# Routing in five batches into fixed regions per expert, with the scatter inside the first pass and one sequence projected ahead of the experts

**Trace summary.** One profiled execution on the slowest core, in us unless ns is written; L12 is line 12 of the kernel. 1 busy time (PEld: TensorE's weight loads), 2 busy tenths in 40 slices (PEclk: granted clock), 3 DMA queues, 4 the chain that ended last, 5 costly groups with the idle time before them and its releaser, 6 DMA issues.

```text
span 922.4 us, 17293 instructions
## 1 busy us (share of the span) xinstructions
PE 749.7 (81%) x4993; PEld 518.6 (56%) x4995; DVE 679.0 (74%) x1255; ACT 586.6 (64%) x1124; POOL 442.8 (48%) x525
## 2 busy tenths in 40 slices
PE   5555404764699879999999999999999999999984
PEld 4555303323477656666665666656666666666663
DVE  2799795662333279898888988979889898897863
ACT  3488500342455667868769687696876967768752
POOL 5233157771000066545656455464554546545554
PEclk9999997788699999999999999999999999999997
DMA  6399614435477631431514415234042240422410
GB/s 200 117 349 347 255 69 132 171 114 165 139 225 222 191 97 44 115 85 56 128 49 102 109 31 128 60 91 122 18 134 65 80 126 27 126 68 73 107 35 23
DMA packets 77588, 110.58 MB, mean 120 GB/s; under 512 B 10508, under 2 KB 58524, under 8 KB 77468
## 3 DMA queue, kind: packets, MB, share of 16 engines
q1 hardware_dynamic: 69392, 90.11, 32.8%
q0 software_dynamic: 6144, 16.79, 5.6%
q10 hardware_dynamic: 2020, 3.28, 1.4%
HBM read 65.45 MB, written 44.70 MB: 119 GB/s over the span
## 4 chain that ended last, share of the span: by engine, by line
PE 51%; ACT 16%; issue 14%; POOL 12%; DVE 4%; DMA 1%; SPq 0%; ACTq 0%; POOLq 0%; DVEq 0%
PE bank L1303 10%; PE bank L1187 8%; POOL sorted_scratch L415 8%; PE bank L1182 7%; PE bank L1324 5%; ACT Em L638 3%; PE bank L1317 3%; PE bank L1239 3%; ACT xc L585 3%; PE bank L1228 3%; PE bankL L1228 2%; POOL rs L402 2%; PE bank L1339 2%; ACT L585 2%; PE bank L1208 2%
## 5 line engine op out<-in xcount | busy, mean ns | idle before, releaser
L940 DVE SCALAR_TENSOR_TENSOR xc<-bank,conv_w_scaled,xc 128x511 f32<-128x511 f32 (+2 forms) x288 | 213.9, 744 | 33.0 <-ACT xc L574 29.0
L1182 PE MATMUL bank<-xT,w_in 128*128 128x512 f16 x576 | 145.2, 390 | 20.2 <-DVE xc L940 10.8
L473 POOL TENSOR_TENSOR y<-y,sz 128x512 f32<-128x512 f32 x48 | 61.1, 1273 | 168.1 <-DVE y L1052 168.1
L1303 PE MATMUL bank<-w_out,y 128*128 128x256 f32 x512 | 124.2, 386 | 7.7 <-DVE BT L984 7.2
L1303 PEld LDWEIGHTS bank<-w_out,y 128*128 128x128 f32 x512 | 98.0, 193 | 27.5 <-DVE BT L984 8.5
L642 ACT ACTIVATE xsT<-bank 128x512 f32<-128x512 f32 x64 | 38.0, 593 | 111.4 <-PE bank L1239 111.4
L574 ACT ACTIVATE xc<-bank,conv_bias_all,conv_w_scaled 128x512 f32<-128x512 f32 x96 | 74.3, 775 | 50.0 <-PE bank L1182 49.9
L1182 PEld LDWEIGHTS bank<-xT,w_in 128*128 128x128 f16 x576 | 57.1, 100 | 86.1 <-issue 19.9
L1187 PE MATMUL bank<-xT,w_in 128*128 128x512 f16 x360 | 89.0, 384 | 3.1 <-DVE S L1069 1.8
L979 DVE SCALAR_TENSOR_TENSOR Em<-Em,bank 128x1024 f32<-128x1024 f32 x64 | 77.5, 1212 | 17.0 <-PE bank L1267 13.2
L415 POOL DMA_INDIRECT sorted_scratch<-xn_all,pos_all x64 | 70.3, 1099 | 31.3 <-issue 19.2
(11 more groups left out here) (217 smaller groups left out, 1613.3 us busy)
## 6 DMA issues: line engine op xcount, KB each, us to landing
ea_by_channel<-ea_scratch SPq DMA_DIRECT2D x32, 512.0 KB, 7.8
sorted_scratch<-zrow SPq DMA_DIRECT2D x18, 512.0 KB, 4.2
ffn_x<-sorted_scratch SPq DMA_DIRECT2D x72, 128.0 KB, 2.6
gate_scratch<-ffn_gate SPq DMA_DIRECT2D x72, 128.0 KB, 2.4
xg<-in_L_attn_x SPq DMA_DIRECT2D x16, 512.0 KB, 4.9
xT_scratch<-xTs SPq DMA_DIRECT2D x16, 512.0 KB, 2.8
xin<-in_L_attn_x SPq DMA_DIRECT2D x16, 512.0 KB, 3.4
out<-ob SPq DMA_DIRECT2D x16, 512.0 KB, 10.6
```

The costliest lines, as they stand in the source:

```text
L940: nc.vector.scalar_tensor_tensor(xc[:, b, u, tap:], bank[u % 2][:, 0:SEQ - tap], cws[:, u, TAPS - 1 - tap:TAPS - tap], xc[:, b, u, tap:], ...
L1182: last = mm(bank[u % 2][:, :], wz[:, w, k, DI + u * P:DI + (u + 1) * P], xT[:, b, a, k, :], start=(i == 0), stop=(i == 3 * KT - 1))
L1303: last = mm(bank[3][:, 2 * P:], y[:, c, k, :], wo[:, k, :], start=(k == 0), stop=(k == ZT - 1))
```

**Starting point.**

| what | value |
|---|---|
| median of 3 runs | 924.37 us (924.25 to 924.91) |
| profiled execution, time / span | 924.17 us / 922.4 us |
| busy in the span: TensorE, VectorE, ScalarE, GpSimd | 81%, 74%, 64%, 48% |
| first pass over the sequences | about 32 to 107 us |
| routing on VectorE, then the 64 scatters | 107 to 120 us, 120 to 210 us |
| first and last work of the expert stage on TensorE | 214.5 us, 318.2 us |
| main stage | 318.7 to 922 us |
| one sequence of the main stage in its steady part | 37.9 us |

**Reference program.**

```python
xn = _layernorm(x)                                   # used by both branches
# branch 1: mixer
zxbcdt = norm2(xn) @ in_proj_w.T                     # z, x/B/C, dt
xBC = silu(conv4(xBC) + conv_b); dt = softplus(dt + dt_bias)
y = chunked_scan(xBC, dt, -exp(A_log)) + D * xs
y = rmsnorm(y * silu(z)) * rms_w
s = xn + y @ out_proj_w.T
# branch 2: one expert per token
scores = einsum('bsd,td->bst', xn, sign(tile_sigs))
idx = argmax(scores, axis=-1)
f = xn @ W[idx] + b[idx]
out = x + s * silu(f)
```

**Change tried.**

- Each expert gets a fixed region of 65 tiles in `sorted_scratch`, so a token's place depends only on the tokens before it. Experts are chosen and places computed in five batches of chunks (8, 12, 16, 16, 12), four of them inside the first pass.
- GpSimd issues up to three scatters behind each power instruction of the first pass as soon as places are known, and the rest behind the pass. The 18 writes of zeros over the whole scratch become 8 small ones and one of 128 rows behind each expert's last row.
- SyncE finds the tile to load in a table: it loads a word from the on-chip memory into a register for every two tiles. Its loops are unrolled. The loads for sequence 0 of the main stage are spread over tiles 12, 24, 36 and 48.
- The expert weights are split inside the first pass. Only sequence 0 is projected ahead of the experts; sequence 1 is projected within sequence 0 of the main stage. The decay, transposes and B·C of the first chunk move from behind expert tile 8 to behind the last tile.

```diff
-SETUP_UNITS = [("x", 0), ("x", 1), ("z", 0), ("x", 2), ("z", 1), ("x", 3), ("z", 2), ("x", 4), ("x", 5), ("z", 3)]
+SLOT = NCH + 1
+DUMP = E * SLOT
+BATCHES = [(0, 8), (8, 20), (20, 36), (36, 52), (52, 64)]
+SCATTERS = 3
...
-            def zeros(n):
-
-                sp.dma_start(sorted_d.rearrange("(n p c) d -> n p (c d)", p=P, c=4)[n], zrow[:, :]).then_inc(zero_written, 16)
+            for k in range(KT):
+                sp.dma_start(fst[:, k, :, :], ffn_W[:, k * P:(k + 1) * P, :].rearrange("e p d -> p e d")).then_inc(fw_loaded[k], 16)
 
             sp.wait_ge(z_ready, 1)
+            for i in range(8):
+                sp.dma_start(sorted_d[(DUMP + i) * P:(DUMP + i + 1) * P, :], zrow[:, :]).then_inc(zero_written, 16)
...
+            for b in range(2):
+                sp.wait_ge(xT_stored[b], 16 * (SEQS // 2 + 1))
+            for b in range(2):
+                sp.dma_start(xT[:, b, :, :, :].rearrange("p a k t -> p (a k t)"), xT_d[b]).then_inc(xT_loaded[b], 16)
+            sp.wait_ge(fw_split, 4)
+            sp.dma_start(fst[0:64, 0, :, :], ffn_b.partition_broadcast(64)).then_inc(fb_loaded, 16)
+
+            sp.wait_ge(ends_ready, 1)
+            for e in range(E):
+                row = nc.sync.value_load(ends[0:1, e:e + 1], min_val=0, max_val=DUMP * P - P)
+                sp.dma_start(sorted_d[bass.ds(row, P), :], zrow[:, :]).then_inc(pads_written, 16)
+
+            sp.wait_ge(csp_ready, 1)
+            for part in range(PARTS):
+                rows = cs_d[part * H:(part + 1) * H, :].rearrange("h (g c l) -> g c h l", c=P // H, l=P)
+                for g in range(4):
+                    sp.dma_start(rows[g], csp[:, part, g * P:(g + 1) * P]).then_inc(cs_stored, 16)
...
+            tiles = sorted_d.rearrange("(n p) d -> n p d", p=P)
+
+            def tile_load(n, word):
+                block = (word & 1023) if n % 2 == 0 else (word >> 10)
+                sp.dma_start(ft[:, n % FG, :], tiles[block]).then_inc(ft_loaded[n % FG], 16)
+
+            def tile_word(n):
+                return nc.sync.value_load(tb[0:1, n // 2:n // 2 + 1], min_val=0, max_val=1024 * (DUMP + 8) - 1)
+
+            sp.wait_ge(tb_ready, 1)
+            sp.wait_ge(zero_written, 16 * 8)
+            sp.wait_ge(pads_written, 16 * E)
             for r in range(4):
                 sp.wait_ge(scattered[r], 16 * SEQS)
-            for r in range(FG):
-                sp.dma_start(ft[:, r, :], sorted_d[r * P:(r + 1) * P, :]).then_inc(ft_loaded[r], 16)
-
-            def expert_io(q, more, first):
-                for r in range(FG):
-                    if first and r == 3:
-
-                        sp.wait_ge(cs_stored, 16)
-                        sp.wait_ge(ea_stored, 64)
-                        sp.wait_ge(main_const, 1)
-                        load_rest(0, 0)
-                    n = FG * q + r
-                    if more:
-                        sp.wait_ge(fT_done, n + 1)
-                        sp.dma_start(ft[:, r, :], sorted_d.rearrange("(n p) d -> n p d", p=P)[n + FG]).then_inc(ft_loaded[r], 16)
-                    sp.wait_ge(fsilu, n + 1)
-                    sp.dma_start(gate_d.rearrange("(n p) d -> n p d", p=P)[n], gt[:, r % 4, :]).then_inc(g_stored[r % 4], 16)
-
-            expert_io(0, True, True)
-            with sp.Fori(1, FT // FG - 1) as q:
-                expert_io(q, True, False)
-            expert_io(FT // FG - 1, False, False)
+            word = None
+            for n in range(FG):
+                if n % 2 == 0:
+                    word = tile_word(n)
+                tile_load(n, word)
+
+            for n in range(FT):
+                if n == 12:
+                    sp.wait_ge(cs_stored, 16 * 4 * PARTS)
+                    sp.wait_ge(ea_stored, 64)
+                    sp.wait_ge(main_const, 1)
+                if n >= 12 and n % 12 == 0 and n <= 48:
+                    load_rest(0, 0, n // 12 - 1)
+                if n + FG < FT:
+                    if n % 2 == 0:
+                        word = tile_word(n + FG)
+                    sp.wait_ge(fT_done, n + 1)
+                    tile_load(n + FG, word)
+                sp.wait_ge(fsilu, n + 1)
+                sp.dma_start(gate_d[n * P:(n + 1) * P, :], gt[:, n % 4, :]).then_inc(g_stored[n % 4], 16)
...
-            def roots(q):
-                for r in range(4):
-                    pool.wait_ge(var_ready, 4 * q + r + 1)
-                    pool.tensor_tensor(rs2[:, r % 2, :, :], var2[:, r % 2, :, :], mhalf[:, :].rearrange("p (c k) -> p c k", k=2), ALU.pow).then_inc(rs_ready, 1)
-
-            with pool.Fori(0, 4) as q:
-                roots(q)
-
-            pool.wait_ge(sd_ready, SEQS)
-            pool.memset(keep[:, :, :], 1.0)
-            link(pool.iota(tile_no[:, :], pattern=[[1, FT]], base=0, channel_multiplier=0, allow_small_or_imprecise_dtypes=True))
-            pool.memset(keep[:, :, 0:1], 0.0).then_inc(const_ready, 1)
-
-            pool.wait_ge(zero_written, 16 * (FT // 4))
-            pool.wait_ge(pos_ready, 1)
-            for n in range(NCH):
+            def scatter(n):
+                for k, (lo, hi) in enumerate(BATCHES):
+                    if n == lo:
+                        pool.wait_ge(pos_ready, k + 1)
+                        pool.wait_ge(xn_ready, hi // CPS)
                 pool.indirect_dma_start(out=sorted_d, out_offset=bass.IndirectOffsetOnAxis(ap=pos_all[:, n:n + 1], axis=0),
                                         in_=xn_all[:, n, :], in_offset=None).then_inc(scattered[n % 4], 16)
-            for r in range(4):
-                pool.wait_ge(scattered[r], 16 * SEQS)
+
+            done = 0
+            for j in range(SEQS):
+                pool.wait_ge(var_ready, j + 1)
+                pool.tensor_tensor(rs2[:, j % 2, :, :], var2[:, j % 2, :, :], mhalf[:, :].rearrange("p (c k) -> p c k", k=2), ALU.pow).then_inc(rs_ready, 1)
+                known = max([hi for lo, hi in BATCHES if j >= hi // CPS - 1 + 3], default=0)
+                for n in range(done, min(done + SCATTERS, known)):
+                    scatter(n)
+                    done = n + 1
+            for n in range(done, NCH):
+                scatter(n)
...
+                    if j in (7, 8):
+                        k = j - 7
+                        act.wait_ge(fw_loaded[k], 16)
+                        act.activation(f2(fw[:, 0, k, :, :]), f2(fst[:, k, :, :]), ACT.Copy, scale=WS).then_inc(fw_high, 1)
...
+            tap_zero(0, 0, 0)
+            tap_zero(0, 0, 1)
+            for k in range(ZT):
+                z_out(0, 0, k, z_bank0(k), ACT.Silu)
+            act.sem_inc(sz_ready, 1)
             act.wait_ge(cs_copied, 1)
-            act.activation(tot_all[:, :, :].rearrange("p c h -> p (c h)"), bank[1][:, :], ACT.Exp).then_inc(exps_done, 1)
-            act.activation(w_all[:, :, :].rearrange("p c h -> p (c h)"), bank[2][:, :], ACT.Exp).then_inc(exps_done, 1)
-
-
-            act.wait_ge(eaT_done, 1)
-            act.activation(eaT[:, :], bank[5][:, :], ACT.Exp).then_inc(exps_done, 1)
-            act.wait_ge(csT_evac, 8)
-            act.dma_start(cs_d, csT[:, :]).then_inc(cs_stored, 16)
+            act.activation(tot_all[:, :, :].rearrange("p c h -> p (c h)"), bank[4][:, :], ACT.Exp).then_inc(exps_done, 1)
+            act.activation(w_all[:, :, :].rearrange("p c h -> p (c h)"), bank[5][:, :], ACT.Exp).then_inc(exps_done, 1)
+            for u in range(2, 5):
+                tap_zero(0, 0, u)
+            act.wait_ge(csp_ready, 1)
+            act.activation(eaT[:, :], bank[3][:, :], ACT.Exp).then_inc(exps_done, 1)
+            tap_zero(0, 0, 5)
...
+            def choose(k):
+
+                lo, hi = BATCHES[k]
+                m = hi - lo
+                v = ce(rt[:, 0:m * E])
+                sc, oh = sd_all[:, lo:hi, 0:E], ohb[:, lo:hi, :]
+                dve.wait_ge(sd_ready, hi // CPS)
+                link(nc.vector.tensor_reduce(sm[:, 0, lo:hi], sc, AX.X, ALU.max))
+                link(nc.vector.tensor_tensor(v, sc, sm[:, 0, lo:hi].unsqueeze(2).to_broadcast([P, m, E]), ALU.is_ge))
+                link(nc.vector.tensor_tensor(v, v, rev[:, :].unsqueeze(1).to_broadcast([P, m, E]), ALU.mult))
+                link(nc.vector.tensor_reduce(sm[:, 1, lo:hi], v, AX.X, ALU.max))
+                nc.vector.tensor_tensor(oh, v, sm[:, 1, lo:hi].unsqueeze(2).to_broadcast([P, m, E]), ALU.is_equal).then_inc(oh_ready, 1)
+                dve.wait_ge(oh_ready, k + 1)
+                link(nc.vector.tensor_reduce(st[:, 0, :], oh.rearrange("p c e -> p e c"), AX.X, ALU.add))
+                nc.vector.tensor_tensor(osum[:, k + 1, :], osum[:, k, :], st[:, 0, :], ALU.add).then_inc(osum_ready, 1)
+
+            def place(k):
+
+                lo, hi = BATCHES[k]
+                m = hi - lo
+                v = ce(rt[:, 0:m * E])
+                dve.wait_ge(rank_mm, k + 1)
+                link(nc.vector.tensor_tensor(v, ce(bank[4][:, 0:m * E]), ohb[:, lo:hi, :], ALU.mult))
```

(224 more changed lines are left out.)

281 lines of the change are left out of this document (81 added, 200 removed).

**Predicted.** The prediction took GpSimd's 64 scatters (70.3 us plus 19.2 us of issue) to bound the kernel between first pass and experts. It summed 924 - 44 (earlier experts) + 1 (expert stage) + 8 (main stage) = 889 us, range 875 to 905.

**After the run.** New time over old: 0.9742, so faster.

The changed kernel takes 900.03 us (896.98 to 901.14) against 924.31 us of the kernel before (median of four runs); the ratio is 0.9742, 95% interval 0.9725 to 0.9759. The profiled execution took 899.3 us, its span is 897.3 us.

The account below looks back on a forecast made before the run.

Parts of the forecast that it names:

- the scatters end near 162 us: Behind the first pass: the 29 scatters left on GpSimd need 41 us after a pass of about 121 us.
- 14 us more: First pass: it grows by 14 us, to about 121 us, with 35 scatters and VectorE's added work in it.
- 5.5 us a sequence: First pass: GpSimd needs 1.64 + 3 x 1.27 us with three scatters, where a sequence took 4.46 us.
- 44 us saved: Start of the experts: near 170 us instead of 214.5 us.
- near 169 us: Ahead of the experts: VectorE ends last, after about 48 us of taps, softplus, tile table and cumulative sums.
- 12.8 us of stalls (7.8 + 5): Expert stage: 7.8 us for a late gate store and about 5 us for the first chunk's preparation go.
- 4 us coming back behind the last tile: End of the expert stage: 4 us of the first chunk's preparation come back behind the last tile.
- 10 us for register loads: Expert stage: a register load per two tiles adds 0.15 us a tile on SyncE, 10 us in all.
- 1 us longer in all: Expert stage: no net gain, perhaps 1 us lost, from the stalls removed, work coming back and register loads.
- The strongest way to a slower kernel: SyncE in the expert stage: 36 register loads of over 1 us each would add about 35 us.
- the 928 us: Whole kernel: its time if register loads cost over 1 us and the first pass grows by 25 us.
- 8 us longer: Main stage, sequence 0: projecting sequence 1 adds ten TensorE groups of 1.3 us, part in gaps.

**Why the prediction of 889 us was near, and where its steps missed.**

The prediction was 889 us with a range of 875 to 905; 900 us was measured, a gain of 24 us where 35 were forecast.

**The main cause of the gain: 35 scatters hide in the first pass.** In the kernel before GpSimd's 64 scatters, 1.40 us each, kept the experts from starting until 214.5 us. With 35 of them between the power instructions of the pass, the last one starts at 158.4 us. With the scatters alone put back behind the pass, and all else as changed, the kernel took 924.96 us, ratio 1.0022 to the kernel before (923.10 us beside it): nothing of the gain is left. In that kernel the experts still started 11.9 us earlier than before, since most of the routing stays in the pass, but what the change costs behind that took it all: 25.0 of the 36.8 us of earlier start are the scatters'. The forecast that the scatters end near 162 us came out (158.4 us plus some 2.6 us to land), partly by luck: the pass ended 2.4 us later than forecast, and a scatter took 1.31 us, not 1.40.

**The growth of the first pass: size near, weight of the causes open in the forecast.** The prediction expected 14 us more. It named 5.5 us a sequence for GpSimd with three scatters and extra work for VectorE, and gave neither its share. The pass grew by 16.3 us. With the scatters put back behind it (only five still fell into its last 7 us) it grew by 12.9 us all the same, and VectorE's busy time there by 12.6 us (65.7 to 78.3). So the work of VectorE, which chooses the experts, places the tokens and splits the weights there, explains nearly all of it, and the scatters add 3.4 us. No run left VectorE's new work out, so what the scatters would cost without it stays open. In plain sequences the scatters do show (5.46 us each with them, 4.46 us without), but where VectorE has batch work they run in its shadow.

**The start of the experts: 44 us saved were forecast, 36.8 came.** This is the term that missed most. The prediction took VectorE as the last engine, near 169 us. VectorE ended at 173.5 us, some 2.4 us of that because the pass was longer than forecast. Behind it the forecast had nothing, but SyncE stood there: it issues in program order, and 12 stores of the cumulative sums (0.64 us each, 166.6 to 174.3 us) stood ahead of the first tile load. The first transpose came at 177.65 us, 4.1 us behind VectorE's end. With only these stores moved behind the first eight tile loads, the first transpose came at 171.5 us, 0.1 us behind VectorE's end, and the kernel took 894.16 us, ratio 0.9700 against 0.9742. These two ratios are too near for the runs alone (their intervals overlap); the vanished 4.1 us are what shows the cause.

**The expert stage: the net was right within 2 us, on costs larger than thought.** The prediction had 12.8 us of stalls (7.8 + 5) going, 4 us coming back behind the last tile and 10 us for register loads, 1 us longer in all. From the first transpose to the main stage's first product it became 3.1 us longer (106.7 to 109.8 us). The term that was sized too small is the register load. With 24 of the 36 table words loaded into registers ahead, two tiles took 2.16 us on SyncE instead of 2.69, and the kernel fell by 9.7 us, ratio 0.9637. That is 0.53 us a word, from which 17 us can be estimated for the 32 loads in the loop, against 10 us in the forecast. Part of it comes back elsewhere: a tile load without a register load comes 1.05 us after the one before, where it was 1.14. The unrolled loop is the likely reason, but no run rolled it up again. The strongest way to a slower kernel, a register load of over 1 us, did not come; the 928 us given for that case, together with a pass 25 us longer, do not follow from its terms either (889 + 25 more for the loads + 11 more for the pass = 925). The stalls that should go were partly replaced by others: the two tile loads issued behind the 512 KB loads for the main stage took 5.8 and 5.3 us to land, and TensorE stood still for 3.6 and 2.2 us before it got them.

The Trainium skill, page "DMA: Bandwidth & Descriptors", section "Latency and other measured facts", gives a `tensor_load` a floor of about 600 ns. The trace agrees for what the register load adds between two tile loads, 0.61 us (1.66 less 1.05 us), and with the word loaded ahead a pair of tiles took 0.53 us less. The instruction that the trace names TENSOR_LOAD takes only 0.27 us by itself (median of 36); the rest are two short instructions behind it and the gaps between them.

The page "Perfetto Trace Analysis" of the Trainium skill, section "What 'DMA-bound' means", names the issuing engine's sequencer as one of the things that a kernel can be bound by, apart from the DMA engines. That section describes the case by a sequencer track full of DMA slices. The expert stage agrees as to the engine: the DMA engines were busy 64% of it, and it became 8.8 us shorter when nothing but SyncE's own register loads was moved. It differs as to the track: SyncE's DMA issues filled about 0.78 us (0.34 + 0.44) of the 1.35 us of a tile, and the register loads counted too.

**The first sequence of the main stage: 8 us longer were forecast, 9.2 came, 1.5 of them with a lower clock.** It now projects the second sequence between its chunks, as later ones do. The 9.2 us lie between the first product of the main stage and the activation of sequence 2 (counted from 0), and behind that point the two kernels differ by 0.5 us in 542. In four variants of the changed kernel that leave this stage as it is (scatters behind the pass, stores moved, words ahead, and the last two together) the same stretch is 7.7 us longer than before (66.1 against 58.4 us). The stretch ahead of it, from the last transpose to the first product, is 9.3 to 10.6 us in those four and 9.0 us here, where it was 6.3 us before. The other 1.5 us fit a fall of TensorE's granted clock to 0.55 in this execution, from 288.4 to 290.9 us, where the other five traces show 1.00. TensorE was busy 65.4 of 67.6 us, where it had been busy 52.5 of 58.4 us, so part of the projection filled idle time, as forecast. No run put that projection back, so it is the cause by the traces alone.

The sum: 36.8 - 3.1 - 9.2 + 0.5 = 25.0 us of span, against a forecast of 44 - 1 - 8 = 35. Seven of the ten missing us lie at the start of the experts, two in the expert stage, and one in the main stage, where the clock's 1.5 us are. With the stores moved and 24 words loaded ahead the kernel took 885.86 us, ratio 0.9598, so in their old places those stores and 24 of the 36 register loads cost about 13 us.

**What to carry to other kernels.**

When long work of one engine is moved off the path, list for every engine what it has in program order ahead of the next stage, the DMA issuing engine too: here 12 small stores, 7.7 us of issue, stood ahead of loads whose data had long been there. An addressing scheme that looks up a table inside a loop must be priced on the engine that paces the loop; loading the words into registers in an idle stretch ahead took 9.7 us off without touching the computation. And when a stage gets extra work on two engines, look at which one was nearly full already. Here VectorE (65.7 of 75.1 us busy) got some 13 us and GpSimd (26.2 of 75.1 us) got 39 us, and the pass grew by 16.3 us.

**What the runs showed of the hardware.**

- GpSimd's indirect scatters hardly disturbed a stage in which VectorE was 89% busy: 33 us of GpSimd time added to a pass of 88 us lengthened it by 3.4 us, and VectorE's busy time there changed by 0.6 us (78.3 to 78.9).
- The issue time of a DMA on SyncE did not follow its size: a tile load of 128 KB took 0.34 us of issue, one of the 12 stores of the cumulative sums, 32 KB each, 0.60 to 0.64 us.
- A register load on SyncE cost 0.53 to 0.61 us of its queue, more than the 0.34 us of issue of a tile load. 24 words could be held in SyncE's registers ahead.
- The granted clock differs between executions in the same place: behind the first product of the main stage it was 0.55 for 2.5 us in one trace and 1.00 in the five others, and the stretch took 67.6 us instead of 66.1. TensorE had been idle for 2.16 us just before, in that trace and in the one with the stores moved alike.
